# Graph attention and mixture of experts in one kernel: when the expert weights are centred, and the order of the first groups

**Profile.** How to read it: one execution, slowest core, us unless ns; L and a number is a source line. 1 busy time by engine, 2 the same in 40 slices (tenths; PEclk the granted TensorE clock), 3 DMA queues, 4 the chain that set the end, 5 groups by cost and what they waited for, 6 DMA issues and landing times.

```text
span 391.7 us, 11362 instructions
## 1 busy us (share of the span) xinstructions
PE 356.1 (91%) x2518; PEld 297.5 (76%) x2518; DVE 320.8 (82%) x1584; ACT 262.8 (67%) x842; POOL 269.0 (69%) x286
## 2 busy tenths in 40 slices
PE   6899999999999969899979999999999999999900
PEld 3687778787878857788858888888888888888800
DVE  4989999999998997797747777777866998898962
ACT  2599998999989834465635555555577777777700
POOL 2005777777777777777777777777777777777770
PEclk9999999999999985999989999999999999999975
DMA  8943656543534432365324433333377375756653
GB/s 214 270 143 122 169 144 189 145 126 117 147 106 129 108 84 76 88 160 115 92 76 115 113 104 103 104 91 102 99 247 266 96 237 159 214 164 185 204 169 107
DMA packets 69121, 55.80 MB, mean 142 GB/s; under 512 B 9240, under 2 KB 62624, under 8 KB 69058
## 3 DMA queue, kind: packets, MB, share of 16 engines
q1 hardware_dynamic: 60386, 38.09, 35.8%
q0 software_dynamic: 8672, 17.00, 12.9%
HBM read 32.73 MB, written 23.29 MB: 143 GB/s over the span
## 4 chain that ended last, share of the span: by engine, by line
PE 54%; DVE 3%; POOL 3%; DMA 2%; issue 2%; ACT 0%; POOLq 0%; DVEq 0%; SPq 0%; ACTq 0%
PE bank L735 25%; PE bank L706 16%; PE bank L726 8%; PE bank L716 4%; POOL expert_results L538 2%; POOL dispatched_rows L527 1%; DMA work<-expert_results 1%; DMA dispatched_rows<-x_all,pos 1%; DVE x_all L1320 1%; DMA expert_results<-y,dest 1%; DMA rows<-dispatched_rows 0%; PE bank L632 0%; DVE x_stats L1138 0%; DVE top_i L1242 0%; DVE logits_of L1226 0%
## 5 line engine op out<-in xcount | busy, mean ns | idle before, releaser
L527 POOL DMA_INDIRECT dispatched_rows<-x_all,pos x128 | 126.9, 991 | 69.1 <-issue 34.1
L538 POOL DMA_INDIRECT expert_results<-y,dest x143 | 140.1, 980 | 43.6 <-issue 33.2
L735 PE MATMUL bank<-w_split,xT_hi 128*128 x286 | 127.0, 444 | 1.2 <-DVE xT_lo L1353 1.2
L944 ACT ACTIVATE silu<-bank,rows 128x256 f32<-128x256 f32 x143 | 67.8, 474 | 73.6 <-PE bank L735 73.6
L1333 DVE SCALAR_TENSOR_TENSOR hid<-bank,rows,silu 128x256 f32<-128x256 f32 x143 | 69.1, 483 | 42.7 <-ACT silu L944 37.0
L706 PE MATMUL bank<-w3s,hidT 128*128 x572 | 89.5, 279 | 1.0 <-DVE end_i L1548 1.0
L706 PEld LDWEIGHTS bank<-w3s,hidT 128*128 128x128 f32 x572 | 75.9, 192 | 15.6 <-issue 3.3
L735 PEld LDWEIGHTS bank<-w_split,xT_hi 128*128 128x128 f32 x286 | 55.2, 193 | 8.2 <-issue 1.4
L735 PE MATMUL bank<-w_split,xT_lo 128*128 x143 | 57.6, 403 | 0.0
L726 PE MATMUL bank<-ident,hid 128*128 128x128 f32 x286 | 55.4, 276 | 0.0
L1320 DVE SCALAR_TENSOR_TENSOR x_all<-work,gate,x_all 128x128 f32<-128x128 f32 x128 | 38.3, 346 | 8.0 <-DMA work<-expert_results 7.8
(11 more groups left out here) (157 smaller groups left out, 613.1 us busy)
## 6 DMA issues: line engine op xcount, KB each, us to landing
rows<-dispatched_rows SPq DMA_DIRECT2D x143, 65.5 KB
work<-expert_results SPq DMA_DIRECT2D x14, 512.0 KB, 6.1
x_all<-in_x SPq DMA_DIRECT2D x16, 256.0 KB, 4.5
work<-in_adj SPq DMA_DIRECT2D x16, 256.0 KB
w_raw<-in_L_ffn_w SPq DMA_DIRECT2D x32, 128.0 KB
out<-x_all SPq DMA_DIRECT2D x7, 512.0 KB
expert_results<-y,dest POOLq DMA_INDIRECT x143, 2.4
w3s<-in_L_ffn_w SPq DMA_DIRECT2D x16, 128.0 KB
```

The costliest lines, as they stand in the source:

```text
L527: nc.gpsimd.indirect_dma_start(out=rows_dram, out_offset=bass.IndirectOffsetOnAxis(ap=pos[:, g, k, q:q + 1].bitcast(U32), axis=0), in_=x_a ...
L538: nc.gpsimd.indirect_dma_start(out=result_dram, out_offset=bass.IndirectOffsetOnAxis(ap=dest[:, n:n + 1].bitcast(U32), axis=0), in_=y_at(n ...
L735: last = nc.tensor.matmul(mlp_ps[n % 2][:, :], rows_part[:, n % 2, :], w[:, w_part:w_part + 2 * H], start=(k == 0), stop=(k == 2))
L944: nc.scalar.activation(silu[:, n % 2, :], mlp_ps[n % 2][:, 0:H], ACT.Silu, scale=rows_at(n, RSTD, RSTD + 1)).then_inc(silu_done, 1)
```

**Timings so far.**

| | before |
|---|---|
| time, median of 3 | 392.99 us |
| the profiled execution's own time | 393.46 us |
| its span in the trace | 391.7 us |
| PE busy | 356.1 us (91%) |
| DVE busy | 320.8 us (82%) |
| ACT busy | 262.8 us (67%) |
| POOL busy | 269.0 us (69%) |
| L527 POOL scatter of tokens | 128 of 991 ns, 126.9 us |
| L538 POOL scatter of results | 143 of 980 ns, 140.1 us |
| chain that ended last | PE 54%, DVE 3%, POOL 3%, DMA 2% |

**Task.**

```python
# x: 64 blocks of 128 tokens x 128 features; adj: 64 x 128 x 128
x = x + gnn(layernorm(x), adj, W, a)
x = x + moe(layernorm(x), gate_w, gate_b, w1, w2, w3)

def gnn(h, adj, W, a):                     # per block
    Wh = h @ W
    e  = leaky_relu(Wh @ a1 + (Wh @ a2).T, 0.2)
    return elu(softmax(where(adj > 0, e, -9e15)) @ Wh)

def moe(x, ...):                           # 16 experts, hidden size 256
    probs = softmax(x @ gate_w + gate_b)
    top_probs, top_idx = top_k(probs, 2)   # normalised to a sum of 1
    out_e = (silu(x @ w1[e]) * (x @ w2[e])) @ w3[e]
    return sum over the two chosen experts of top_prob * out_e
```

**Modification.** Expert e's weights are centred five turns later, so that the first turns have none; three raw experts are held in SBUF instead of two, and their loads come behind those of x. Experts 12 to 15 have no turn left: they are done after the last full turn, two at a time, in the banks of `wh` and of the transposed probabilities, both free by then. The first tiles start behind them. The early experts' spread moves to the bank of `hT`. `first_choice` stands next to `choices` in the body. The first turns of TensorE, ScalarE and VectorE are written in a new order.

```diff
-    S = 2
+    S = 3
+        def weights_bank(e):
+            return h2T_ps if e < LATE else (wh_ps, pT_ps)[e % 2]
-        WEIGHTS_AT_X2T = [min(g + 2, E) for g in range(GROUPS)]
-        X2T_AT_WEIGHTS = [max(e - 1, 0) for e in range(E)]
+        LATE = E - 4
+        WEIGHTS_AT_X2T = [max(g - 3, 0) for g in range(GROUPS)]
+        X2T_AT_WEIGHTS = [e + 4 for e in range(LATE)]
 # loads: load_x(4..7) now ahead of load_w12(0..S-1); later load_w12(g - 10) beside load_adj(g)
 # TensorE
             def body(it):
                 do(p_transposed, it - 2)
                 do(z_of_rows, it - 1)
-                do(weights_less_rounded, it - 2)
+                do(weights_less_rounded, it - 7)
...
-                do(weights_centred, it - 1)
+                do(weights_centred, it - 6)
                 do(z_of_columns, it)
 # TensorE, first turns
             h_transposed(1)
-            weights_centred(0)
-            projected(1)
-            weights_less_rounded(0)
             z_of_columns(1)
             z_of_rows(1)
+            p_transposed(0)
+            projected(1)
             h_transposed(2)
-            p_transposed(0)
-            weights_centred(1)
             attended(0)
             z_of_columns(2)
             p_transposed(1)
-            weights_less_rounded(1)
...
 # TensorE, after the last turn
             attended(GROUPS - 1)
             early_experts_spread()
+            ranks(GROUPS - 3)
+            logits(GROUPS - 2)
+            weights_centred(LATE - 1)
+            weights_centred(LATE)
+            weights_centred(LATE + 1)
+            weights_less_rounded(LATE - 1)
+            x2_transposed(GROUPS - 1)
+            weights_less_rounded(LATE)
+            weights_less_rounded(LATE + 1)
+            rest_of_group(GROUPS - 3)
+            ranks(GROUPS - 2)
+            weights_centred(LATE + 2)
+            weights_centred(LATE + 3)
+            logits(GROUPS - 1)
             load_expert(0)
             tile(-2)
-            ranks(GROUPS - 3)
-            logits(GROUPS - 2)
+            rest_of_group(GROUPS - 2)
+            weights_less_rounded(LATE + 2)
+            weights_less_rounded(LATE + 3)
+            ranks(GROUPS - 1)
             pe.wait_ge(w12_lo_done, E)
             tile(-1)
-            x2_transposed(GROUPS - 1)
-            rest_of_group(GROUPS - 3)
-            ranks(GROUPS - 2)
+            rest_of_group(GROUPS - 1)
             tile(0)
-            logits(GROUPS - 1)
             tile(1)
...
 # ScalarE
             def body(it):
                 do(exponential, it - 1)
-                do(weights_rounded, it)
+                do(weights_rounded, it - 5)
                 do(normalised, it + 2)
                 do(copy_pT, it)
-                do(weights_rest, it)
+                do(weights_rest, it - 5)
...
 # VectorE
             def body(it):
...
                 do(choices, it - 2)
+                do(first_choice, it - 2)
                 do(sum_inverse, it)
...
                 do(x_variance, it + 4)
-                do(first_choice, it - 2)
 # VectorE, first turns, up to the positions of group 3
...
-            sum_inverse(5)
             two_best(3)
+            x2_statistics(4)
             best_indices(3)
-            root_1(8)
-            mask_of(8)
+            x2_variance(4)
             choices(3)
-            x_statistics(9)
-            root_2(8)
+            first_choice(3)
             negated(6)
-            root_of_x(8)
+            root_1(8)
+            divided(5)
+            root_2(8)
             ranks_kept(3)
+            root_of_x(8)
             positions(3)
-            first_choice(3)
-            root_of_x2(8)
-            divided(5)
             shift_of(8)
+            x_statistics(9)
+            root_of_x2(8)
```

More of the change, by code:

```diff
@@ L425, in _ @@
             assert E == GROUPS
+            for g in range(A, 2 * A):
+                load_x(g)
             for e in range(S):
                 load_w12(e)
-            for g in range(A, 2 * A):
-                load_x(g)
             for g in range(A, GROUPS):
@@ L432, in _ @@
                 do(load_x, g + A)
-                load_w12(g - A + S)
+                if g - 10 >= S:
+                    load_w12(g - 10)
                 load_w3(g - A)
+            for e in range(GROUPS - 10, E):
+                load_w12(e)
             for e in range(E - A, E):
-                if e + S < E:
-                    load_w12(e + S)
                 load_w3(e)
@@ L639, in weights_centred @@
                     pe.wait_ge(dve_const, 2)
-                wait(pe, h2T_copied, X2T_AT_WEIGHTS[e])
-                wait(pe, w12_lo_done, e)
-                nc.tensor.matmul(h2T_ps[:, :], centre[:, :], w12_raw[:, e % S, :],
+                if e < LATE:
+                    pe.wait_ge(h2T_copied, X2T_AT_WEIGHTS[e])
+                    wait(pe, w12_lo_done, e)
+                elif e < LATE + 2:
+                    pe.wait_ge(wh_copied, GROUPS)
+                    pe.wait_ge(pT_copied, GROUPS)
+                else:
+                    pe.wait_ge(w12_lo_done, e - 1)
+                nc.tensor.matmul(weights_bank(e)[:, :], centre[:, :], w12_raw[:, e % S, :],
                                  start=True, stop=False, skip_group_check=True).then_inc(w12_centred, 1)
@@ L646, in weights_less_rounded @@
                 pe.wait_ge(w12_hi_done, e + 1)
-                nc.tensor.matmul(h2T_ps[:, :], minus[:, :], w12_split[:, e * W:e * W + 2 * H],
+                nc.tensor.matmul(weights_bank(e)[:, :], minus[:, :], w12_split[:, e * W:e * W + 2 * H],
                                  start=False, stop=True, skip_group_check=True).then_inc(w12_rest, 1)
@@ L675, in early_experts_spread @@
                 pe.wait_ge(early_done, 1)
-                pe.wait_ge(wh_copied, GROUPS)
-                nc.tensor.matmul(wh_ps[:, 0:EARLY_TILES], n_over[:, 0:1].to_broadcast([P, P]), ident[:, 0:EARLY_TILES],
+                pe.wait_ge(hT_copied, GROUPS)
+                nc.tensor.matmul(hT_ps[:, 0:EARLY_TILES], n_over[:, 0:1].to_broadcast([P, P]), ident[:, 0:EARLY_TILES],
                                  start=True, stop=True).then_inc(early_spread, 1)
@@ L713, in tile @@
                     pe.wait_ge(rows_in[n % V], n // V * 16 + 16)
+                    if n == 0:
+                        pe.wait_ge(early_of_done, 1)
                     if n == SPREAD_AT:
@@ L775, in _ @@
             x2_transposed(0)
+            projected(2)
+            logits(0)
+            h_transposed(3)
             attended(1)
[L777 to L780, removed]
+            p_transposed(2)
             ranks(0)
-            p_transposed(2)
-            weights_less_rounded(2)
             z_of_columns(3)
             z_of_rows(3)
+            attended(2)
             x2_transposed(1)
-            attended(2)
             h_transposed(4)
-            rest_of_group(0)
             projected(3)
             logits(1)
-            weights_centred(3)
             z_of_columns(4)
+            rest_of_group(0)
             z_of_rows(4)
@@ L796, in _ @@
             p_transposed(3)
-            weights_less_rounded(3)
             projected(4)
             h_transposed(5)
+            attended(3)
             x2_transposed(2)
-            attended(3)
-            weights_centred(4)
+            projected(5)
             logits(2)
+            rest_of_group(1)
             z_of_columns(5)
             p_transposed(4)
+            x2_transposed(3)
             z_of_rows(5)
-            rest_of_group(1)
             ranks(2)
-            weights_less_rounded(4)
-            projected(5)
-            x2_transposed(3)
             h_transposed(6)
             attended(4)
-            weights_centred(5)
+            weights_centred(0)
+            logits(3)
             z_of_columns(6)
-            logits(3)
             for it in range(7, GROUPS + 1):
@@ L821, in _ @@
             p_transposed(GROUPS - 1)
-            weights_less_rounded(E - 1)
+            weights_less_rounded(LATE - 2)
             x2_transposed(GROUPS - 2)
@@ L988, in _ @@
             root_exp(1)
-            relu(0)
             root_ln(2)
             root_exp(2)
-            copy_wh(0)
+            relu(0)
             copy_hT(1)
-            weights_rounded(0)
             probabilities(0)
             root_ln(3)
+            root_exp(3)
+            copy_wh(0)
+            relu(1)
+            copy_pT(0)
             copy_wh(1)
[L998 to L1001, removed]
             copy_hT(2)
             probabilities(1)
-            weights_rounded(1)
             exponential(0)
-            weights_rest(1)
-            copy_pT(1)
+            normalised(3)
             relu(2)
@@ L1012, in _ @@
             root_exp(4)
-            normalised(3)
+            copy_pT(1)
             probabilities(2)
-            weights_rounded(2)
+            copy_wh(2)
             copy_hT(3)
-            copy_wh(2)
+            copy_pT(2)
             exponential(1)
-            weights_rest(2)
```

(182 more changed lines are left out.)

15 lines of the change are left out of this document (4 added, 11 removed).

**Effect.** Run time stayed within half a per cent, down by 0.23%.

| | before | after |
|---|---|---|
| time, median of 16 runs beside one another | 393.01 us (392.25 to 394.22) | 392.18 us (391.35 to 393.05) |
| ratio after/before, 95% interval | | 0.9977 (0.9968 to 0.9985) |
| the profiled execution's own time | 393.46 us | 391.94 us |
| its span in the trace | 391.7 us | 390.2 us |
| PE busy | 356.1 us | 354.1 us |

The kernel is 0.83 us faster, 0.23%. The forecast was 2.0 us.

What follows compares the result with a forecast made beforehand. The prediction took GpSimd's unbroken row of scatters to bound the kernel; half of VectorE's early idle time given back, with the hand-over costing nothing, made 393.0 - 2.0 = 391.0 us, range 389.6 to 392.9.

Steps and rivals of the forecast that it cites:

- GpSimd's row bounds the kernel: GpSimd's 128 dispatch and 143 result scatters, 32.43 to 381.53 us, run nearly without gaps; everything after the last hangs on it.
- VectorE's idle time at the start is given back by half, 2.0 us: VectorE idles 3.78 us between 10 and 65 us; about half, 2.0 us, was to be given back.
- Group 0's positions: Ahead of GpSimd's first scatters: about 1.5 us earlier, so that GpSimd's own queue does not take the gain away.
- Group 3's positions and first choice come 2.0 us earlier: At GpSimd's last data wait well above 0.30 us, 1.04 us, released at 65.02 by VectorE: release 2.0 us earlier.
- The rival: At group 3's positions, now behind group 5's division and attention: GpSimd gets them no earlier, 393.3 us; no separate chance given.
- The end moves by as much as group 3's scatters: From group 3 on GpSimd never waits again, so the end moves by as much as group 3's positions and first choice.
- What the passage to the tiles loses goes into TensorE's slack and costs nothing: Hand-over to the experts: five experts' weights, perhaps 6 us on TensorE, fill holes, 8.72 us of slack and a wait for rows.

**Why the gain is there, and why it is smaller than forecast.**

The main cause: the end hangs on GpSimd, which sends 128 scatters of tokens and 143 of results one behind the other, with a fixed 0.30 us between two, from 32.43 to 381.53 us before the change and from 30.37 to 379.97 after it. The change lets it begin earlier. When GpSimd was held for 9.8 us ahead of its first result scatter, the last scatter and the end came 10.1 us later than after the change (400.3 against 390.2 us in the traces), though the last y was ready 12.5 us before its scatter. When TensorE got three more weight matmuls at the passage to the tiles, its last y came 6.0 us later and the last scatter not at all; the end moved by 1.1 us. The gain is smaller than the lead: of 2.91 us at group 3's first scatter 1.56 reach the last one in the traces. Of this loss 0.87 us come from scatters that start while VectorE runs certain instructions and then last longer, between group 3 and group 12 by 3.05 us in all instead of 2.19.

- **GpSimd's row bounds the kernel, although the chain of waits names TensorE for 54%.** Right: both of these runs show it. What to read was not the busy share (69%) but the timeline: one scatter every 1.26 to 1.28 us for 350 us, without a hole of more than 1.04.
- **VectorE's idle time at the start is given back by half, 2.0 us.** About right: between 10 and 65 us it is idle 1.55 us instead of 3.78, so 2.23 us. Group 0's positions were forecast 1.5 us earlier, and the first scatter came 2.06 us earlier; five traces with the same new order have 1.27 to 2.06. With the weights later but the first groups in their old order, it came 1.09 us earlier, so by this one trace the removed weights are half of it or more.
- **Group 3's positions and first choice come 2.0 us earlier.** Mis-sized in the other direction: 2.91 us (2.51 in a second trace of the same kernel, 2.14 to 2.91 over the five traces with this order; the one that was compared is the earliest). Moving only the first choice in the kernel before cut the wait ahead of group 3 from 1.04 to 0.54 us; that half microsecond was not in the sum. The rival, that the new order would make VectorE wait elsewhere and leave GpSimd no earlier, did not come about.
- **The end moves by as much as group 3's scatters.** This is the step that failed. Of 2.91 us only 1.56 arrive at the last scatter in the traces, and the medians differ by 0.83 us. GpSimd indeed never waits for data again, but its scatters are not of constant length: one that starts while VectorE runs an instruction with two inputs in SBUF, or the mask's copy from SBUF to SBUF, lasts longer by about what that instruction has left. From group 3 to group 12 this adds 3.05 us instead of 2.19, and the stretch takes 94.41 us instead of 93.54. Five traces with the new order of the first groups have 94.41 to 94.79 us there, three with the old one 93.46 to 93.91. That is 0.9 us given back in the two traces compared, in no row of the waits. At group 12 the five new-order traces are 0.9 to 2.0 us ahead of the trace before, and the gain in the medians, 0.83 us, lies just below that. The results' scatters took another 0.47 us longer in the profiled execution (182.84 against 182.37 us from the first result to the last); there the other traces of either order lie between 182.4 and 183.8, so one pair of traces does not show that this part belongs to the change.
- **What the passage to the tiles loses goes into TensorE's slack and costs nothing.** Right in the profiled execution (the last y at 371.37 us, 8.6 us ahead of its scatter, against 8.7 before): a wait for rows of 2.85 us at 202 us, and half the full clock behind it, were gone after the change. But not always. The third layer of the first tile comes 2.97 us later, and a wait for rows behind the 16 stores of zeros, near 190 us, can come on top. Behind such a wait TensorE also had half the full clock for 3.4 us. In the kernel with the weights later but the first groups in their old order that layer came 4.7 us later than after the change, the wait was 2.10 us, and with the half clock the last y was at 379.55 us in the trace; GpSimd then had to wait for y's, and the span was 393.4 us. With three more weight matmuls in the passage the median was 393.07 us and no gain was left (ratio 1.0002). The changed kernel, timed again on another chip, showed no gain clear of noise (0.06%, ratio 0.9983 to 1.0005); with the stores of zeros spread out it gained 0.21% (0.9970 to 0.9987). How much of the missing gain is this, and how much the longer scatters, the runs don't settle, since those two intervals overlap.

So the direction and the place were right, and the gain was less than half of the forecast one: the sum took a lead at 62 us for a lead at the end.

**What to carry to other kernels.**

An engine that works at a fixed rhythm without holes can bound the kernel at a middling busy share (69% here); look for it in the timeline, and test it by holding that engine alone. A lead that it gets at the start must be carried through hundreds of its instructions, so compare its milestones one by one (first, a middle one, last) before the whole lead is put into the sum. Compare them over several executions, too: here the same front half differed by 0.8 us from one to the next, as much as the whole gain. Before work is moved to a passage where another engine has slack, ask how much of the slack chance already takes there, and not only in the one execution that was profiled.

**What the runs showed of the hardware.**

An indirect DMA's time on GpSimd depends on what VectorE is doing when it starts. In the traces, behind `work<-work,x_all` and `x_all<-work` (both inputs in SBUF, 0.67 us) or the mask (0.42 us), 150 of 157 scatters ran on for what was left of VectorE's instruction less 0.11 to 0.15 us, up to 1.51 us in all instead of 0.96. Behind the division `work<-bank,inv_sum`, which is as long (0.69 us) but has its large input in PSUM, 55 scatters started and none was longer by over 0.06 us. The Trainium skill, "SBUF — State Buffer", section "Who interferes with whom", says that VectorE and GpSimd share one pair of SBUF ports, that a VectorE instruction in a two-port mode, or one with two SBUF inputs while GpSimd's reads SBUF, contends with it, and that whichever issues first blocks the other fully. The traces agree for scatters that start behind an instruction with two SBUF inputs: one that starts 0.39 us before its end is 0.27 us longer, one that starts 0.66 us before it 0.54 us. Where the two start within 0.04 us of each other, seven scatters are longer and seven are not, and the traces do not show which issued first. Nor do they show in which mode the mask runs.

TensorE's clock in the passage to the tiles did not come back in the profiled execution with the weights that were put there. Busy time, granted clock, DMA share and GB/s from 140 to 160 us, before:

```profile
140.00:160.00 20.00, 16.42 (x117) 12.68 (x116) 15.48 (x90) 7.89 (x22) 15.12 (x17) 0.74 0.27 72
```

and after:

```profile
140.00:160.00 20.00, 16.36 (x93) 10.99 (x92) 10.47 (x66) 9.97 (x23) 15.35 (x16) 0.74 0.58 152
```

0.74 of full speed in both: of its two levels, 1.2 and 2.4 GHz, TensorE had the lower for about half of the stretch, from about 145 us on. In both traces it had waited for other engines again and again before that, 1.22 us at the longest before the change and 1.20 us after. But this is not fixed by the kernel. The changed kernel in its second trace had nearly the same waits ahead of the passage (1.18 us at the longest) and this:

```profile
140.00:160.00 20.00, 15.28 (x100) 10.06 (x98) 11.72 (x72) 11.25 (x26) 15.12 (x17) 0.91 0.62 154
```

There the lower level came only at about 150 us, behind a wait of 1.39 us, and lasted about 3.4 us, and the first third layer ran at 157.83 us instead of 159.47.

Near 190 us the three traces in which TensorE waited 1.64, 2.10 and 2.48 us for rows all have the lower level for about 3.4 us, which begins near the end of the wait or up to 1.3 us after it; with a wait of 1.0 us (the second trace of the changed kernel) or none, the granted clock stays at 1.00 there.
